# A recommendation network's top layers, turned round: samples stationary, weights streamed in rows of 512

## The diff under test

The top layers keep 128 samples stationary and stream weights, 512 columns per matmul, in one pass per tile. The split weights of three layers (16 pieces of 1,024 columns) stay resident, split once from two staging buffers; the fourth top layer runs in float32, and the last is a multiply and a sum on DVE. As a result now has samples on the partitions, it is drained by ACT, turned back by four transposes on TensorE, given its bias by DVE, and rounded by ACT, with DVE making the remainder. All top matmuls of a tile are in the three-product form. The dot products are moved from the accumulator into `dot` first, by ACT and DVE, 16 samples of each group at a time are then placed into `pairs`; `feats` holds a feature's 32 samples next to each other, so the dot products' matmuls read it in steps of 32 elements. The ring of gathered rows shrinks from 36 to 16. New dot products of a tile come after all top layers of the tile before.

```diff
+TOP = [(KT, 1024), (8, 1024), (8, 512), (4, 256)]
+WIDE = 512
+GROUPS = [(0, 0), (0, 1), (1, 0), (1, 1), (2, 0), (3, 0)]
+TOP_AT = [0, 4096, 12288]
+SPLIT_COLS = 16384
+TOP_BIAS = [N_BOTTOM, N_BOTTOM + 8, N_BOTTOM + 16]
...
+def products(group):
+    kt = TOP[GROUPS[group][0]][0]
+    out = []
+    for first in range(0, kt, 4):
+        for k in range(first, first + 4):
+            out += [(k, "hi", "hi"), (k, "hi", "lo")]
+        out += [(k, "lo", "hi") for k in range(first, first + 4)]
+    return out
...
+    def dots(b):
+        if b == TILES:
+            return
+        work.append(("first", b))
+        for c in range(CHUNKS):
+            work.append(("chunk", b * CHUNKS + c))
+            if c % 2:
+                work.append(("place", b * 2 + c // 2))
+    bottom(0, 1, 2, 3)
...
+            work.append(("turn", b, g))
...
+        if early:
+            piece(9, 10)
+        mm(1, 0, 4)
+        turn(0)
+        mm(1, 4)
+        low(0)
+        bank(b + 1, 1)
+        if early:
+            piece(11)
+        mm(2, 0, 4)
+        turn(1)
+        mm(2, 4, 12)
+        low(1)
+        mm(2, 12)
...
+    turns = [x for x in work if x[0] in ("bank", "turn")]
+    turn_at = {x: n for n, x in enumerate(turns)}
+    accs = [("bottom", i) for i in range(N_BOTTOM)] + [("take", b, g) for b in range(TILES) for g in range(len(GROUPS))]
+    acc_at = {x: n for n, x in enumerate(accs)}
+    def act_takes(n):
+        return sum(x[0] == "bottom" or x[2] < 5 for x in accs[:n])
+    def turned_tops(b, g):
+        return b * 5 + g + 1
+    def split_tops(b, g):
...
-        feats = sb("feats", [P, QUAD, GROUP, QUAD])
+        mask = sb("mask", [P, WIN], U32)
...
+        w_hi = sb("w_hi", [P, SPLIT_COLS], F32R)
+        w_lo = sb("w_lo", [P, SPLIT_COLS], F32R)
...
+        feats = sb("feats", [P, GROUP, QUAD, QUAD])
...
+        dot = sb("dot", [P, 2, NF, GROUP, HALF_X])
+        staged = sb("staged", [P, STAGES, PIECE])
...
+            for p in range(PIECES):
+                if p >= STAGES:
+                    sp.wait_ge(w_lo_ready, p - STAGES + 1)
+                sp.dma_start(staged[:, p % STAGES, :], top_w[:, p * PIECE:(p + 1) * PIECE])\
+                  .then_inc(staged_loaded[p % STAGES], 16)
...
-                    mm = pe.matmul(dots[0:DOT_ROWS, n % 2, x, 0:GROUP * NF],
-                                   feats[:, i, :, :].rearrange("p s f -> p (s f)")[:, 0:DOT_ROWS], feats[:, i, :, 0:NF],
+                    mm = pe.matmul(dots_ps[0:DOT_ROWS, n % 2, x, 0:GROUP * NF],
+                                   feats[:, :, :, :].rearrange("p s f i -> p (s f) i")[:, 0:DOT_ROWS, i], feats[:, :, 0:NF, i],
                                    start=True, stop=True)
...
+                for i in range(first, last):
+                    k, x_part, w_part = steps[i]
+                    at = TOP_AT[layer] + k * TOP[layer][1] + part * WIDE
...
+                    w = (w_hi if w_part == "hi" else w_lo)[:, at:at + WIDE]
+                    op = pe.matmul(acc[:, n % 2, :], x, w, start=i == 0, stop=i == len(steps) - 1)
+                if last == len(steps):
+                    op.then_inc(group_done, 1)
...
+                for m in range(4):
+                    tr = pe.transpose(turned[:, n % 2, m, :], drained[:, a % 2, m * P:(m + 1) * P], ident[:, :])
+                tr.then_inc(turned_done, 1)
...
+            def piece(p):
+                act.wait_ge(staged_loaded[p % STAGES], 16 * (p // STAGES + 1))
+                nc.scalar.copy(w_hi[:, p * PIECE:(p + 1) * PIECE], staged[:, p % STAGES, :]).then_inc(w_hi_ready, 1)
...
-                for s in range(GROUP):
-                    src = dots[QUAD * s:QUAD * s + NF, n % 2, :, s * NF:(s + 1) * NF].rearrange("p i c -> p c i")
-                    at = b * TILE + s * QUAD + c * CHUNK
-                    for q in range(3):
-                        nc.scalar.copy(pairs[QUAD * q:QUAD * q + NF, :, at:at + CHUNK], src[:, q * KT:(q + 1) * KT, :])
-                    nc.scalar.copy(pairs[QUAD * 3:QUAD * 3 + NF, 0, at:at + CHUNK], src[:, 3 * KT, :])
-                    nc.scalar.copy(pairs[QUAD * 3:QUAD * 3 + WIN, 1, at:at + CHUNK], src[0:WIN, NF - 1, :])\
...
+                for s in range(2):
+                    op = nc.scalar.copy(dot[0:NF, h, :, s, x * CHUNK:(x + 1) * CHUNK],
+                                        dots_ps[QUAD * s:QUAD * s + NF, n % 2, :, s * NF:(s + 1) * NF].rearrange("p i c -> p c i"))
+                op.then_inc(act_dot, 1)
...
+                for q in range(3):
+                    nc.scalar.copy(to(pairs[QUAD * q:QUAD * q + NF, :, :]), dot[0:NF, h, q * KT:(q + 1) * KT, :, :])\
+                      .then_inc(a_placed, 1)
+                nc.scalar.copy(to(pairs[QUAD * 3:QUAD * 3 + NF, 0:1, :]), dot[0:NF, h, 3 * KT:3 * KT + 1, :, :])
+                nc.scalar.copy(to(pairs[QUAD * 3:QUAD * 3 + WIN, 1:2, :]), dot[0:WIN, h, NF - 1:NF, :, :])\
+                  .then_inc(a_placed, 1)
+                act.wait_ge(b_placed, m + 1)
+                if b > 0:
+                    act.wait_ge(group_done, acc_at["take", b - 1, 1] + 1)
+                nc.scalar.copy(columns(0, h)(pairs_hi), to(pairs)).then_inc(pairs_hi_ready, 1)
...
+                nc.scalar.copy(drained[:, a % 2, :], acc[:, a % 2, :]).then_inc(act_taken, 1)
...
+                nc.scalar.activation(xt_hi[layer][:, part * 4:part * 4 + 4, :].rearrange("p m i -> p (m i)"), full[:, :],
+                                     ACT.Relu).then_inc(x_hi_ready, 1)
...
+            def piece(p):
+                dve.wait_ge(w_hi_ready, p + 1)
+                c = slice(p * PIECE, (p + 1) * PIECE)
+                nc.vector.tensor_tensor(w_lo[:, c], staged[:, p % STAGES, :], w_hi[:, c].bitcast(F32), ALU.subtract)\
+                  .then_inc(w_lo_ready, 1)
...
+                for s in range(2, GROUP):
+                    op = nc.vector.tensor_copy(
+                        dot[0:NF, h, :, s, x * CHUNK:(x + 1) * CHUNK],
+                        dots_ps[QUAD * s:QUAD * s + NF, n % 2, :, s * NF:(s + 1) * NF].rearrange("p i c -> p c i"))
...
+                for q in range(GROUP):
+                    w = min(KT, WIN - q * KT)
+                    dve.wait_ge(a_placed, 4 * m + q + 1)
+                    op = nc.vector.copy_predicated(
+                        to(pairs[QUAD * q:QUAD * q + NF, 0:w, :]),
+                        mask[0:NF, q * KT:q * KT + w].unsqueeze(2).unsqueeze(3).to_broadcast([NF, w, GROUP, HALF_X]),
+                        dot[0:NF, h, WIN + q * KT:WIN + q * KT + w, :, :])
+                op.then_inc(b_placed, 1)
+                dve.wait_ge(pairs_hi_ready, m + 1)
+                nc.vector.tensor_tensor(columns(0, h)(pairs_lo), to(pairs), columns(0, h)(pairs_hi).bitcast(F32), ALU.subtract)\
...
+                nc.vector.tensor_tensor(y, acc[:, a % 2, 0:256], bias3_all[:, :], ALU.add).then_inc(last_step, 1)
+                dve.wait_ge(last_step, 4 * b + 1)
+                nc.vector.scalar_tensor_tensor(out=y, in0=y, scalar=0.0, in1=last_all[:, :], op0=ALU.max, op1=ALU.mult)\
+                  .then_inc(last_step, 1)
...
+                nc.vector.tensor_reduce(score[:, :], y, AXIS.X, ALU.add).then_inc(last_step, 1)
...
+                nc.vector.tensor_tensor(full[:, :].rearrange("p (m i) -> p m i", m=4), turned[:, n % 2, :, :],
+                                        bias[:, c:c + 4].unsqueeze(2).to_broadcast([P, 4, TILE]), ALU.add)\
+                  .then_inc(turned_free[n % 2], 1)
...
+                nc.vector.scalar_tensor_tensor(out=xt_lo[layer][:, m, :].rearrange("p m i -> p (m i)"), in0=full[:, :], scalar=0.0,
+                                               in1=xt_hi[layer][:, m, :].rearrange("p m i -> p (m i)").bitcast(F32),
+                                               op0=ALU.max, op1=ALU.subtract).then_inc(x_lo_ready, 1)
```

More of the change, by code:

```diff
@@ L73 @@
 CHUNKS = TILE // (GROUP * CHUNK)
-W_RING = 4
-W_AHEAD = W_RING - 1
-ROW_RING = 36
+HALF_X = 2 * CHUNK
 PIECE = 1024
-LOADS = [(0, m, 2) for m in range(0, 8, 2)] + [(1, m, 1) for m in range(8)] + [(2, m, 1) for m in range(4)] + [(3, 0, 2)]
+PIECES = SPLIT_COLS // PIECE
+STAGES = 2
+ROW_RING = 16
 def bank_tables(bank):
     return range(bank * BANK_TABLES, min(T, (bank + 1) * BANK_TABLES))
-def order():
[L94 to L127, removed]
@@ L134 @@
-TILE_PLACES = [
[4 rows of a table removed]
[L139 to L154, removed]
+def products(group):
[6 more added lines that the diff above has]
+    return out
@@ new lines, in order, with bottom, bank, piece @@
+def order():
+    work = []
+    def bottom(*groups):
+        work.extend(("bottom", i) for i in groups)
+    def bank(b, j):
+        if b < TILES:
+            work.append(("bank", b * BANKS + j))
+    def piece(*pieces):
+        work.extend(("piece", p) for p in pieces)
+    def dots(b):
[7 more added lines that the diff above has]
+    bottom(0, 1, 2, 3)
+    bank(0, 0)
+    bottom(4)
+    piece(0)
+    bottom(5)
+    bank(0, 1)
+    piece(1)
+    bottom(6)
```

(264 more changed lines are left out.)

310 lines of the change are left out of this document (121 added, 189 removed), and 4 rows, old and new, of the table TILE_PLACES.

## What the kernel has to compute

```python
x = pad(numerical, 13 -> 16 columns)                       # 512 samples
for w, bias in ((bw0, bb0), (bw1, bb1), (bw2, bb2)):       # 16 -> 512 -> 256 -> 128
    x = relu(x @ w + bias)
bottom_out = x
emb_out = emb_tables[t][cat_features[:, t]]                # 26 tables, rows of 128 float32
feats = concatenate([bottom_out[:, None, :], emb_out], 1)  # 27 features of 128
Z = einsum('bnd,bmd->bnm', feats, feats)
pair = Z[:, upper triangle without diagonal]               # 351 numbers a sample
x = concatenate([bottom_out, pair, zeros], 1)              # 480
for i, (w, bias) in enumerate(tops):                       # 480 -> 1024 -> 1024 -> 512 -> 256 -> 1
    x = x @ w + bias
    if i < 4: x = relu(x)
```

## Where the time went without the edit

| | before |
|---|---|
| time, median of 3 runs (range) | 220.94 us (219.76 to 221.34) |
| profiled execution | 221.99 us, span 219.6 us, granted TensorE clock 0.938 of full |
| busy PE / PEld / DVE / ACT / POOL | 188.3 / 167.1 / 106.3 / 128.9 / 100.9 us |
| chain that ended last, by engine | PE 55%, ACT 22%, POOL 11%, issue 7%, DMA 3%, DVE 2% |
| ACT, one 128x512 result moved out of the accumulator | 687 ns |
| ACT, one 128x512 bank into `feats` (steps in the target) | 1,050 ns |
| ACT, rounding 128x1024 weights; DVE, their remainder | 1,051 ns; 1,226 ns |
| ACT copies `pairs<-dots`: 27x32; 27x8 | 176 ns; 155 ns |
| one 512 KB load, issue to landing | 4.1 us |

### One profiled run, no edit

One profiled execution on the slowest core, in us unless ns is written; L12 is line 12 of the kernel. 1 busy time (PEld: TensorE's weight loads), 2 busy tenths in 40 slices (PEclk: granted clock), 3 DMA queues, 4 the chain that ended last, 5 costly groups with the idle time before them and its releaser, 6 DMA issues.

```text
span 219.6 us, 3876 instructions
## 1 busy us (share of the span) xinstructions
PE 188.3 (86%) x1324; PEld 167.1 (76%) x1324; DVE 106.3 (48%) x349; ACT 128.9 (59%) x478; POOL 100.9 (46%) x109
## 2 busy tenths in 40 slices
PE   3994994786499998759999996996786999999996
PEld 1332441675499998759999995996676999999993
DVE  3001012079620227884052859955965786665420
ACT  2313333199524349975564999457976996666532
POOL 3777777777777777778787775000000000000000
PEclk9999999679669999997999998899669999999999
DMA  4966665766666663432233332000000000000000
GB/s 110 318 196 179 149 158 163 220 151 149 155 187 179 164 154 52 55 53 49 51 48 51 50 63 47 1 0 3 0 3 0 3 0 3 0 0 3 0 0 0
DMA packets 7008, 17.40 MB, mean 79 GB/s; under 512 B 2608, under 2 KB 2864, under 8 KB 6990
## 3 DMA queue, kind: packets, MB, share of 16 engines
q0 software_dynamic: 3328, 6.82, 17.6%
q1 hardware_dynamic: 3662, 10.35, 14.6%
HBM read 17.16 MB, written 0.00 MB: 78 GB/s over the span
## 4 chain that ended last, share of the span: by engine, by line
PE 55%; ACT 22%; POOL 11%; issue 7%; DMA 3%; DVE 2%; DVEq 0%
PE acc L355 19%; ACT pairs L482 14%; POOL rows L332 11%; PE acc L376 9%; PE acc L380 9%; PE acc L377 9%; PE dots L407 6%; ACT pairs L484 4%; PE turned L392 3%; DMA rows<-emb,row_index 2%; ACT pairs L485 2%; DVE pairs L576 1%; DMA cat_i<-cat 1%; ACT feats L470 1%; ACT top_hi L454 0%
## 5 line engine op out<-in xcount | busy, mean ns | idle before, releaser
L332 POOL DMA_INDIRECT rows<-emb,row_index x104 | 100.5, 967 | 34.1 <-issue 31.1
L576 DVE COPY_PREDICATED pairs<-mask,dots 27x32 f32<-27x32 uint32 (+1 forms) x256 | 46.8, 183 | 18.0 <-ACT pairs L485 13.6
L376 PE MATMUL acc<-top_hi,w_hi 128*128 128x256 f32 x144 | 42.3, 293 | 0.1
L407 PE MATMUL dots<-feats 128*123 128x108 f32 x256 | 35.1, 301 | 8.1 <-DVE pairs L576 7.4
L377 PE MATMUL acc<-top_hi,w_lo 128*128 128x256 f32 x144 | 41.4, 288 | 0.0
L380 PE MATMUL acc<-top_lo,w_hi 128*128 128x256 f32 x144 | 41.4, 287 | 0.0
L407 PEld LDWEIGHTS dots<-feats 128*123 128x123 f32 x256 | 33.3, 214 | 9.6 <-DVE pairs L576 8.5
L482 ACT COPY pairs<-dots 27x32 f32<-27x32 f32 x192 | 33.8, 176 | 11.4 <-PE dots L407 8.5
L355 PE MATMUL acc<-plain,raw 128*128 128x128 f32 (+1 forms) x276 | 39.7, 298 | 0.0
L454 ACT ACTIVATE top_hi<-acc,bias 128x256 fp32r<-128x256 f32 (+1 forms) x40 | 17.3, 433 | 32.9 <-PE acc L380 20.8
L355 PEld LDWEIGHTS acc<-plain,raw 128*128 128x128 f32 x276 | 33.0, 192 | 4.1 <-issue 3.3
(11 more groups left out here) (33 smaller groups left out, 132.0 us busy)
## 6 DMA issues: line engine op xcount, KB each, us to landing
raw<-top_w SPq DMA_DIRECT2D x17, 512.0 KB, 4.1
rows<-emb,row_index POOLq DMA_INDIRECT x104, 3.5
raw<-bottom_w SPq DMA_DIRECT2D x2, 512.0 KB, 4.4
raw<-bottom_w SPq DMA_DIRECT2D x1, 128.0 KB, 3.5
ident<-identity SPq DMA_DIRECT2D x1, 64.0 KB, 5.1
cat_i<-cat SPq DMA_DIRECT2D x1, 52.0 KB, 1.8
mask<-b_mask SPq DMA_DIRECT2D x1, 52.0 KB, 5.6
raw<-bottom_w SPq DMA_DIRECT2D x1, 32.0 KB, 1.7
```

The source lines that it names most:

```text
L332: pool.indirect_dma_start(rows[:, c % ROW_RING, :], None, emb, bass.IndirectOffsetOnAxis(ap=row_index[:, c:c + 1], axis=0),).then_inc(gath ...
L376: pe.matmul(acc[:, i % 2, 0:HALF], wh, hi, start=k == 0, stop=False)
L407: mm = pe.matmul(dots[0:DOT_ROWS, n % 2, x, 0:GROUP * NF], feats[:, i, :, :].rearrange("p s f -> p (s f)")[:, 0:DOT_ROWS], feats[:, i, :, ...
L576: last = nc.vector.copy_predicated(pairs[QUAD * q:QUAD * q + NF, 0:w, at:at + CHUNK], mask[QUAD * q:QUAD * q + NF, q * KT:q * KT + w, :], ...
```

## On the chip

Run time went up by 28.7%.

The changed kernel takes 284.21 us (median of 10 runs, 281.36 to 286.59) against 221.14 us before (median of 10 runs): 1.287 times the time before, 95% interval 1.281 to 1.294. Some runs are disturbed, with a lower granted clock and a longer time; the ratios given here leave them out, the medians do not, so the two need not divide exactly.

The account below looks back on a forecast made before the run. TensorE was taken to bound the kernel after the first tile's gathers, except between dot products and the layer reading them, where ACT and DVE do. Gains of 6 and 14 us against 22 us of costs gave 222 us, range 204 to 248.

Parts of the forecast that it names:

- The top layers' matmul time hardly changes: Top layers on TensorE: 106 us before, 100 us after with fourth layer in float32 and extra transposes; gain 6 us.
- The stage around the dot products shrinks from 17.5 to about 11 us a tile: First dot products to first top matmul: larger, fewer copies save some 5 us four times; gain about 14 us.
- The rival, reads in steps: Dots matmuls reading `feats` in 128-byte steps: 1.72 us per eight products becomes 3.4, kernel 246 us; chance three in ten.
- Weight splitting before the first dots, +7 us: Start of kernel: weights split before the first dots, which move from 40 to about 47 us.
- After the third layer PE waits some 2.5 us four times: After each tile's third layer: PE waits for drain, turn, bias and relu, some 2.5 us four times.
- The last bank, the tail and restarts at half clock add about 5 us: Last bank, kernel tail and half-clock restarts: one joint cost of about 5 us, within the 22 us against the gain.
- The old order filled part of the wait with other work: Wait between dots and top layers: the old order hid part of it, so the stage's gain is about 14 us.

## Afterwards

### Why the kernel came out slower, and the prediction wrong

The forecast was 222 us with a range of 204 to 248 us; the kernel took 284.21 us, 63 us more than before. The main cause is the dot-product stage, by what its matmuls read and by where it stands in the order. Its matmuls load their stationary operand in steps of 128 bytes and so take 14.7 us a tile, where with neighbouring elements they took 7.1 us at full clock. And the stage and the layer that reads it now follow one another with nothing between them: TensorE stands idle, and the matmuls behind the gap start at half clock.

The account: with the feature buffer alone put back, so that the matmuls read neighbouring elements, the kernel took 260.0 and 262.6 us in the two shortest of four runs (median 265.57), some 22 us less. Without the loads of 14 of the 16 weight pieces it took 272.65 us (11.6 us less), with the output stored in four rows 278.92 us (5.3 us less). With all three it took 245.65 us (38.6 us less), and with, on top, the next tile's dot products placed among the third layer's matmuls 219.78 us (another 25.9 us). That is the 63 us, and a little more. The last two kernels leave out weight loads, and the order's share was measured with the three others undone; on the changed kernel as it is it was not tried. Nor was the shorter ring of gathered rows, 16 instead of 36 slots; TensorE waited 11.2 us for such rows, 7.0 us before, and it still waited 10.6 us in the kernel of 219.78 us.

Point by point:

- **"The top layers' matmul time hardly changes"**: right, and a little too kind. A gain of 6 us was forecast; 384 products at 0.23 us, the float32 layer and the turns make 105 us against 106 us. A product of 512 columns costs 0.23 us, twice one of 256 before, so the wider stream itself gains nothing. The first two layers save some 11 us by an estimate from these prices, as those of two tiles no longer run in float32; the turns (9 us) and the fourth layer, now in float32 (8 us instead of some 6), use it up.
- **The stage around the dot products shrinks from 17.5 to about 11 us a tile, a gain of 14 us after 6 us off for what the old order hid**: this step failed. The stage took 18.2 us on every tile. What was left to ACT and DVE held: 3.5 us behind the last product, where some 4 us were allowed. What failed was taking 1.72 us per eight products over from the old layout: it became 3.7 us. That price was also one at full clock; the row of the first dots before, 6.71 us for 32 records at a granted clock of 0.52, was already twice as slow. With neighbouring elements the stage took 11.8 us at full clock and up to 14.9 us on the first tile.
- **The rival, reads in steps**: it was named, given three chances in ten, and priced at 3.4 us per eight products and 24 us in all. It came true at 14.72 / 4 = 3.7 us; taking it out gave some 22 us of time and 24.0 us of TensorE. Its 246 us still fall 38 us short, for the reasons below. Its evidence was to hand: bank copies with steps in the target took 1.05 us against 0.69 us, and the change moved those steps into TensorE's reads. The Trainium skill ("SBUF — State Buffer", the note on cachelines) says that each access which crosses to a new 16-byte line pays a penalty. The trace agrees, with 0.23 against 0.11 us per record. The note does not tell the two operands apart. Here the steps of the stationary one are enough: with only the stream put in runs the dots still took 13.7 us.
- **Weight splitting before the first dots, +7 us**: right in size (49.0 us for the first dots against 40.4), but only half of the term. The later pieces stood in ACT's order ahead of the drains of the first tile, so its top layers took 45.5 us, against 36.2 us in the second. Without the later loads it was 38.5 us.
- **After the third layer PE waits some 2.5 us four times**: right. The waits for the drain and for the relu there make about 2 us a tile.
- **"The last bank, the tail and restarts at half clock add about 5 us"**: the most undersized term. The last store alone kept the end waiting 7.1 us (0.9 us before); the wait behind the last bank was 5.7 us over three tiles; and after each dots stage the first 12 matmuls took 4.4 to 5.5 us instead of 2.8 (6.2 instead of 3.7 us for 16 in the last tile), some 9 us in all. Together over 20 us. Several small things in one term, with no row for any, was the mistake.
- **"The old order filled part of the wait with other work"**: right, and worth more than was allowed. In the forecast it stood as 6 us off a gain of 20. The 17.5 us were the first tile's, and were taken four times; on later tiles the old order ran other layers' matmuls in the stage, and TensorE's waits for placed pairs came to 13.4 us over all four tiles (15.8 us with those for the last features and for the last layer's input):

```profile
PE dots L407 <- DVE pairs L576: 7.4, 6, 2.4
...
PE acc L355 <- DVE pairs L576: 6.0, 2, 3.7
```

In the changed kernel TensorE waited 14.0 us for the rounded pairs, 11.2 us for the last features before the dots and 6.3 us for the fourth layer's input, 31.5 us in all. Spreading the new dots among other matmuls, as the old order did, gave 25.9 us.

### What to carry to other kernels

When a copy is made cheap by turning a buffer's layout, ask who reads that buffer and in what step: here the price moved to the reader, TensorE's stationary operand, and was paid on every matmul. A rebuild is worth what its order lets run at the same time, so count the idle gaps and the slow matmuls behind each gap before counting products. Here a store with the long axis within a row cost the end 0.9 us, one with a single value per partition 7.1 us.

### What the runs showed of the hardware

- With a stationary operand of 123 float32 columns loaded in steps of 128 bytes a matmul record took 0.23 us, at a mean granted clock of 0.79 as at 0.88 (14.71 and 14.72 us for 64). Within one tile 29 records passed in 6.0 us at a granted clock of 0.50 and 40 in 8.6 us at 0.99 to 1.00. With both operands contiguous the same records went with the clock: 0.11 us at 1.00, 0.16 us at 0.68. Here the slow reads were not made slower by a lower clock.
- Streaming 108 columns in the same steps added only 1.0 us to 13.7 us for 64 records behind such loads. What steps in the stream alone would cost was not measured.
- A store of 128 values of 4 bytes, one per partition, kept the end waiting 7.1 us; one of four rows of 512 bytes, 0.9 us, like the single 2 KB row before.
